# An audio tower on one core: relative scores open the first attention's score bank, router logits become columns of the second attention, new stage orders

### What does this kernel compute?

```python
def _L0_tok_ref(x, ...):      # depthwise conv of 7 taps, pointwise conv, relu, max over pairs: 62 tokens
    y = jnp.real(jnp.fft.fft2(h))
    return (y - mu) * jax.lax.rsqrt(var + EPS) * gamma + beta
def _L0_attn_ref(x, ...):     # 8 heads, keys of 64, values of 96
    content = jnp.einsum('bhtk,bhsk->bhts', q + r_w_bias[None, :, None, :], k)
    rel = jnp.einsum('bhtk,rhk->bhtr', q + r_r_bias[None, :, None, :], r_k)
    rel = relative_shift(rel)
    attn = jax.nn.softmax(content + rel, axis=-1)
    ...
def _L0_ffn_ref(x, ...):      # rmsnorm, 8-bit activations, ternary weights, silu(gate) * up
def _L1_attn_ref(x, ...):     # 12 heads of 16, 3 key heads, rotary positions
    ...
    return out @ Wo.T
def _L1_ffn_ref(x, ...):      # 8 experts of 512, the best one per token
    route = jax.nn.softmax(hidden_states @ router_w + router_b, axis=2)
    ...
h = _L0_tok_ref(x, ...)
h = h + _L0_attn_ref(_layernorm(h), ...)
h = h + _L0_ffn_ref(_layernorm(h), ...)
h = h + _L1_attn_ref(_layernorm(h), ...)
h = h + _L1_ffn_ref(_layernorm(h), ...)
```

### What does the change do?

Bank a1: the identity product with the shifted relative scores starts the bank's sum, and queries times keys are added behind it. Router: 8 columns are put to the second attention's input and output projections, so that its residual carries the logits, scaled by a new GpSimd product `deviation`; the router's own transpose, copy and products go. The second block of a transposed row now holds channels 64 to 191 on 128 partitions (it held 128 to 191 on 64), so one copy of 128 x 256 takes the place of two or three. The channel DFT takes two products in place of three, the input's transposes three in place of four. All five engines get new stage orders.

```diff
 def a_scores(m):
-    after_previous(pe, a_yread, m)
     for hp in range(HP):
         for b in range(2):
-            mm(pa1[...], qw[...], kBD[...], start=hp == 0, stop=False)
+            last = mm(pa1[...], qw[...], kBD[...], start=False, stop=hp == HP - 1)
+    last.then_inc(a_s, 1)
 def a_add_relative(m):
     pe.wait_ge(a_rel, 32 * m + 32)
+    after_previous(pe, a_yread, m)
-    mm(pa1[...], ident[:, :], rel_skew[...], start=False).then_inc(a_s, 1)
+    mm(pa1[...], ident[:, :], rel_skew[...], stop=False)
 def t_dft(m):
     mm(pt[:, 0:D], hT[:, 0:2, :]..., c_dft[:, 0, :], stop=False)
-    for b in range(2):
-        mm(pt[b * TP:(b + 1) * TP, 0:D], hT[:, 2, :], c_dft[:, 1 + b, :], start=False).then_inc(t_z, 1)
+    mm(pt[:, 0:D], hT[:, 2:4, :]..., c_dft[:, 1, :], start=False).then_inc(t_z, 1)
 def copy_rows(dst, src, sig):
-    copy(dst[:, 0, :], src[:, 0:P])
-    copy(dst[0:KB, 1, :], src[0:KB, P:2 * P]).then_inc(sig, 1)
+    copy(dst[:, :, :].rearrange("p a b -> p (a b)"), src[:, 0:2 * P]).then_inc(sig, 1)
 def b_project(m):
-    last = mm(pb0[:, 0:QKV1], b_xT[:, kt, :], c_wqkv1[:, kt, :], ...)
+    last = mm(pb0[:, 0:QKV1 + NE], b_xT[:, kt, :], c_wqkv1[:, kt, :], ...)
 def b_output(m):
-    last = mm(pb0[:, 0:D], oT1[:, kt, :], c_wo1[:, kt, :], ...)
+    last = mm(pb0[:, 0:D + NE], oT1[:, kt, :], c_wo1[:, kt, :], ...)
-def r_transpose(m):
-    ...
-def r_route(m):
-    ...
 def scale_and_shift(k):
     ...
+    if k == "f":
+        pool.tensor_tensor(out=deviation[:, :], in0=var[k][:, :], in1=rstd[k][:, :],
+                           op=ALU.mult).then_inc(deviation_ready, 1)
     pool.tensor_tensor(out=shift[k][:, :], in0=neg_mean[k][:, :], in1=rstd[k][:, :], ...)
 def b_rotate(m):
+    dve.wait_ge(deviation_ready, m + 1)
+    c.mark(v.tensor_scalar(res_b[:, D:D + NE], pb0[:, QKV1:QKV1 + NE], deviation[:, :], None, ALU.mult))
     c.mark(v.tensor_tensor(rot_c[:, :, :], qk, ...))
-    c.mark(v.tensor_tensor(rot_s[:, :, 0:hd], ...))
-    c.link(v.tensor_tensor(rot_s[:, :, hd:HD], ...))
+    c.link(v.tensor_tensor(rot_s..., halves[:, :, ::-1, :], ...))
 def r_choose(m):
-    c.link(v.tensor_tensor(lg[:, :], pa0[:, LG:LG + NE], c_rb[:, :], ALU.add))
+    c.link(v.scalar_tensor_tensor(lg[:, :], res_m[:, D:D + NE], rstd["b"][:, :], c_rb[:, :], ALU.mult, ALU.add))
 overlapped(sp, (
-    (2, a_skew), (0, t_load_x)))
+    (3, a_skew), (0, t_load_x)))
 overlapped(pe, (
-    (3, a_project), (5, b_transpose), (4, a_output), (5, b_project), (3, a_relative), (2, t_pointwise),
-    (5, b_transpose_qk), (3, a_project_v), (4, f_transpose_x), (5, b_scores), (4, f_project_up),
-    (4, f_project_gate), (3, a_scores), (6, r_transpose), (3, a_add_relative), (2, t_dft), (6, r_route),
-    (5, b_probs_transpose), (2, t_dft_seq), (3, a_probs_transpose), (5, b_values), (3, a_values),
-    (5, b_transpose_o), (6, r_rank), (4, f_transpose_y), (1, t_transpose), (5, b_output),
-    (3, a_transpose_heads), (2, a_transpose), (4, f_down)))
+    (5, f_down), (7, r_rank), (3, a_project), (5, b_transpose), (4, a_output), (5, b_project),
+    (3, a_relative), (2, t_pointwise), (5, b_transpose_qk), (3, a_project_v), (4, f_transpose_x),
+    (5, b_scores), (4, f_project_gate), (4, f_project_up), (2, t_dft), (3, a_add_relative),
+    (3, a_scores), (5, b_probs_transpose), (2, t_dft_seq), (3, a_probs_transpose), (5, b_values),
+    (3, a_values), (5, b_transpose_o), (1, t_transpose), (4, f_transpose_y), (5, b_output),
+    (2, a_transpose), (3, a_transpose_heads)))
 overlapped(act, (
-    (5, b_copy_probs), (3, a_copy_probs), (4, f_round_y), (5, b_copy_o), (6, r_expo), (4, f_copy_y),
-    (1, t_copy_x), (2, a_normalise_in), (3, a_copy_heads_hi), (2, a_copy_x), (1, t_middle_tap),
-    (3, a_copy_heads_lo), (4, b_normalise_in), (4, b_copy_x), (2, a_copy_k), (4, b_copy_v),
-    (2, a_copy_rel_odd), (3, f_normalise_in), (2, a_copy_rel_even), (2, a_bias_qw), (3, f_round_x),
-    (4, b_copy_q), (5, r_keep), (3, f_copy_x), (2, a_copy_v1), (2, a_copy_v0), (5, r_normalise_in),
-    (3, f_tanh_gate), (1, t_relu), (5, r_copy_x), (4, b_expo), (3, f_square_y), (1, t_copy_z), (2, a_expo)))
+    (4, f_tanh_gate), (3, a_copy_v0), (5, b_expo), (3, a_copy_v1), (2, t_copy_z), (4, f_square_y),
+    (3, a_expo), (5, b_copy_probs), (6, r_keep), (3, a_copy_probs), (4, f_round_y), (5, b_copy_o),
+    (2, a_normalise_in), (6, r_expo), (4, f_copy_y), (1, t_copy_x), (2, a_copy_x), (3, a_copy_heads_hi),
+    (1, t_middle_tap), (3, a_copy_heads_lo), (4, b_normalise_in), (2, a_copy_k), (4, b_copy_x),
+    (4, b_copy_v), (5, r_normalise_in), (2, a_copy_rel_even), (2, a_copy_rel_odd), (3, f_normalise_in),
+    (2, a_bias_qw), (4, b_copy_q), (3, f_round_x), (3, f_copy_x), (1, t_relu)))
 overlapped(dve, (
-    (4, f_residual), (1, t_convolve_1), (2, a_bias_q), (1, t_convolve_2), (3, a_residual), (4, b_rotate),
-    (3, f_gain_x), (3, f_quantise_x), (4, b_key_blocks), (1, t_pool), (4, b_max_scores), (3, f_silu),
-    (2, a_max_scores), (3, f_gain_y), (5, r_choose), (3, f_quantise_y), (1, t_moments),
-    (5, r_choose_one), (4, b_normalise), (1, t_norm), (2, a_normalise), (5, r_slots), (4, b_residual)))
+    (6, r_slots), (1, t_convolve_1), (2, a_bias_q), (1, t_convolve_2), (3, a_residual), (4, b_rotate),
+    (3, f_gain_x), (5, r_choose), (3, f_quantise_x), (4, b_key_blocks), (1, t_pool), (5, r_choose_one),
+    (4, b_max_scores), (3, f_silu), (2, a_max_scores), (3, f_gain_y), (1, t_moments), (3, f_quantise_y),
+    (1, t_norm), (4, b_normalise), (2, a_normalise), (4, b_residual), (3, f_residual)))
 overlapped(pool, (
-    (5, b_scale), (3, a_scale), (3, f_inv_sqrt_x), (2, a_keep), (3, f_dequant_x), (3, f_inv_sqrt_y),
-    (1, t_inv_sqrt), (3, f_dequant_y), (1, t_scale), (5, r_scatter), (3, f_scale)))
+    (5, f_inv_sqrt_x), (5, f_dequant_x), (5, f_inv_sqrt_y), (4, a_keep), (3, t_inv_sqrt),
+    (5, f_dequant_y), (3, t_scale), (5, f_scale), (7, r_scatter), (6, b_scale), (4, a_scale)))
```

More of the change, by code:

```diff
@@ L91, in audio_tower @@
                 wq0, wk0, wv0, wo0, bo0, rk_feat, wrk, bias_q, w_in, g_in, w_out, g_out,
-                wqkv1, wo1, rope, blocks, ident_in, router_w, router_b, w1, w2, w3, tri, real, prefer, region, steps, tokens, earlier, out):
-    LG, RK, TT = 2 * P + 32, 2 * P, 2 * P + 16
+                wqkv1, wo1, wo1_back, rope, blocks, ident_in, router_w, router_b, w1, w2, w3, tri, real, prefer, region, steps, tokens, earlier, out):
+    RK, TT = 0, 16
     routed = nc.dram_tensor("routed", ((NE + 1) * CAP, ROW), FP32).ap()
@@ L137, in audio_tower @@
         c_wpw = lp("c_wpw", [P, 3, D])
-        c_dft = lp("c_dft", [P, 3, D])
+        c_dft = lp("c_dft", [P, 2, D])
         c_dft_seq = lp("c_dft_seq", [P, 3, P])
@@ L141, in audio_tower @@
         c_beta = lp("c_beta", [P, D])
-        x_tok = lp("x_tok", [SEQ, 2, D])
+        x_tok = lp("x_tok", [SEQ, 2 * D])
         xT_lo = lp("xT_lo", [P, 2, XW])
@@ L147, in audio_tower @@
         pooled = lp("pooled", [P, 3, T])
-        hT = lp("hT", [P, 3, TP])
+        hT = lp("hT", [P, 4, TP])
         z_sb = lp("z_sb", [P, D])
@@ L161, in audio_tower @@
         a_in = lp("a_in", [P, D])
-        res_a, res_f, res_b, res_m = (lp(f"res_{k}", [P, D]) for k in "afbm")
+        res_a, res_f = (lp(f"res_{k}", [P, D]) for k in "af")
+        res_b, res_m = (lp(f"res_{k}", [P, D + NE]) for k in "bm")
         hold_a = lp("hold_a", [P, D])
@@ L195, in audio_tower @@
         f_yqT = lp("f_yqT", [P, HID0 // P, P], BF16)
-        c_wqkv1 = lp("c_wqkv1", [P, KT, QKV1])
-        c_wo1 = lp("c_wo1", [P, KT, D])
+        c_wqkv1 = lp("c_wqkv1", [P, KT, QKV1 + NE])
+        c_wo1 = lp("c_wo1", [P, KT, D + NE])
+        c_wo1_back = lp("c_wo1_back", [P, KT, D])
+        rw_centred = lp("rw_centred", [P, KT, NE])
         c_rope = lp("c_rope", [P, 2, HD])
@@ L294, in audio_tower @@
             "heads_done", "heads_ready", "heads_transposed", "oT_ready", "y_done", "y_read", "out_ready"))
-        (r_xpose, r_xTr, r_l, r_max, r_sum, r_onehot, r_ranked, r_read, r_slot, r_scattered) = (sem(f"r_{k}") for k in (
-            "transposed", "xT_ready", "logits_done", "max_ready", "exp_sum_ready", "chosen", "ranks_done", "ranks_read",
+        deviation_ready = sem("deviation_ready")
+        (r_max, r_sum, r_onehot, r_ranked, r_read, r_slot, r_scattered) = (sem(f"r_{k}") for k in (
+            "max_ready", "exp_sum_ready", "chosen", "ranks_done", "ranks_read",
             "slots_ready", "scattered"))
@@ L351, in load_weights @@
         def load_weights(queue, es, landed):
-            for part, src, r in ((0, w1, slice(0, KB)), (1, w2, slice(KB, P))):
-                queue.dma_start(w_sb[:, es, part, :], src[es, 0:P, :].rearrange("e p n -> p e n")).then_inc(landed, 16)
-                queue.dma_start(w_sb[r, es, 2, :], src[es, P:D, :].rearrange("e p n -> p e n")).then_inc(landed, 16)
+            for part, src, rows, r, rest in ((0, w1, slice(0, P), slice(KB, P), slice(P, D)),
```

(113 more changed lines are left out.)

93 lines of the change are left out of this document (41 added, 52 removed).

### Where does the old version spend its time?

How to read it: one execution, slowest core, us unless ns; L and a number is a source line. 1 busy time by engine, 2 the same in 40 slices (tenths; PEclk the granted TensorE clock), 3 DMA queues, 4 the chain that set the end, 5 groups by cost and what they waited for, 6 DMA issues and landing times.

```text
span 1143.6 us, 31757 instructions
## 1 busy us (share of the span) xinstructions
PE 1027.4 (90%) x9690; PEld 782.2 (68%) x9723; DVE 823.1 (72%) x2769; ACT 767.0 (67%) x2257; POOL 392.9 (34%) x1193
## 2 busy tenths in 40 slices
PE   3769989999999999999999999999999888999995
PEld 2546666766676666666766666767666677888884
DVE  2547878888888887888888888888887554555553
ACT  2447878877788878887888888878787532333331
POOL 2013333444344433333434434443344211222222
PEclk9989999999999999999999999999999999999999
DMA  6361111111111111111111111111111550122221
GB/s 228 115 174 35 35 42 40 47 40 40 40 40 40 51 47 40 49 46 41 40 40 40 40 40 40 47 40 40 40 42 41 138 175 29 54 61 59 59 58 38
DMA packets 75316, 67.29 MB, mean 59 GB/s; under 512 B 39373, under 2 KB 64752, under 8 KB 75152
## 3 DMA queue, kind: packets, MB, share of 16 engines
q1 hardware_dynamic: 65856, 51.16, 15.4%
q0 software_dynamic: 3680, 9.38, 2.3%
q10 hardware_dynamic: 5744, 6.29, 2.0%
HBM read 36.57 MB, written 30.53 MB: 59 GB/s over the span
## 4 chain that ended last, share of the span: by engine, by line
PE 41%; issue 21%; DMA 11%; DVE 11%; ACT 8%; POOL 3%; SPq 3%; POOLq 1%; DVEq 0%; ACTq 0%
PE bank_a L611 23%; DMA rel_skew<-rel_scores 6%; PE bank_b L611 5%; DMA rel_scores<-rel_tok 5%; PE bank_t L611 5%; PE bank_a L614 4%; PE bank_b L614 3%; ACT a_xT L960 2%; DVE o L1346 2%; PE bank_f L611 1%; DVE res_a L1316 1%; SPq L436 1%; ACT rel_tok L960 1%; ACT f_sq L1140 1%; ACT p L1167 1%
## 5 line engine op out<-in xcount | busy, mean ns | idle before, releaser
L1270 DVE SCALAR_TENSOR_TENSOR conv_lo<-xT_lo,c_taps,conv_lo 128x248 f32<-128x248 f32 x192 | 90.3, 470 | 29.0 <-ACT conv_hi L1011 29.0
L611 PE MATMUL bank_a<-a_xT,c_wq 64*128 64x128 f32 (+1 forms) x512 | 75.2, 289 | 17.8 <-ACT a_xT L960 17.8
L1215 ACT ACTIVATE e_tanh<-bank_a 128x512 f32<-128x512 f32 x34 | 20.3, 597 | 99.8 <-PE bank_a L611 99.8
L611 PEld LDWEIGHTS bank_a<-a_xT,c_wq 64*128 64x128 f32 (+1 forms) x512 | 63.0, 192 | 29.2 <-issue 19.6
L526 POOL TENSOR_TENSOR var_y<-ssq_y,c_eps 128x1 f32<-128x1 f32 x32 | 10.6, 331 | 198.8 <-ACT f_sq L1140 198.8
L611 PE MATMUL bank_a<-e_xT,w_now 128*128 128x128 f32 x544 | 68.8, 280 | 6.9 <-DVE e_gate L1574 1.4
L611 PE MATMUL bank_a<-c_wv,a_xT 64*64 64x384 f32 (+1 forms) x512 | 74.1, 503 | 0.7 <-ACT rel_tok L960 0.7
L611 PEld LDWEIGHTS bank_a<-e_xT,w_now 128*128 128x128 f32 x544 | 63.3, 191 | 15.9 <-issue 13.2
L611 PE MATMUL bank_a<-a_xT,c_wk 64*128 64x128 f32 (+1 forms) x512 | 70.0, 283 | 0.0
L611 PE MATMUL bank_a<-c_wo,oT 128*128 128x192 f32 x384 | 67.8, 326 | 0.0
L1274 DVE SCALAR_TENSOR_TENSOR conv_hi<-xT_hi,c_taps,conv_hi 128x124 f32<-128x124 f32 x192 | 65.4, 341 | 0.0
(11 more groups left out here) (270 smaller groups left out, 3130.0 us busy)
## 6 DMA issues: line engine op xcount, KB each, us to landing
rel_scores<-rel_tok SPq DMA_DIRECT2D x32, 492.0 KB, 2.6
rel_skew<-rel_scores SPq DMA_DIRECT2D x64, 124.0 KB, 3.1
x_tok<-in_x SPq DMA_DIRECT2D x32, 187.5 KB
routed<-pad_rows SPq DMA_DIRECT2D x8, 579.0 KB, 5.9
e_rest<-routed SPq DMA_DIRECT2D x34, 97.0 KB, 2.0
e_tok<-routed SPq DMA_DIRECT2D x34, 96.0 KB, 2.0
w_sb<-in_w ACTq DMA_DIRECT2D x2, 1152.0 KB, 11.9
w_sb<-in_w ACTq DMA_DIRECT2D x2, 1024.0 KB, 6.6
```

The source lines that it names most:

```text
L611: return nc.tensor.matmul(dst, lhsT, rhs, start=start, stop=stop)
L1215: nc.scalar.activation(e_tanh[:, :], pa0[:, :], ACT.Tanh, scale=0.5).then_inc(e_tanhr, 1)
L1270: c.mark(v.scalar_tensor_tensor(conv_lo[:, :, :], xT_lo[:, :, k:k + PAIRS], c_taps[:, 0, k:k + 1], conv_lo[:, :, :], ALU.mult, ALU.add))
```

### How fast was the old version?

| | |
|---|---|
| time, median of 3 | 1147.58 us |
| the profiled execution's span | 1143.6 us |
| TensorE busy | 1027.4 us, 90% |
| VectorE busy | 823.1 us, 72% |
| ScalarE busy | 767.0 us, 67% |
| GpSimd busy | 392.9 us, 34% |

### Faster or slower?

The kernel now needs 1.0% less time.

The kernel after takes 1135.65 us (median of 4 runs, 1134.3 to 1136.99) against 1147.59 us: a ratio of 0.9897, with a 95% interval of 0.9872 to 0.9923. That is 12 us faster, not the 35 us forecast.

What follows compares the result with a forecast made beforehand. The prediction took TensorE to bound the 32-tile loop: 1.2 us of removed work less 0.1 us of waits saves 1.1 us per tile, 35 us in all, giving 1112 us, range 1093 to 1138.

Steps and rivals of the forecast that it cites:

- the 35 us forecast: Whole kernel: 1.1 us saved in each of 32 tiles, 35 us in all, giving 1112 us.
- TensorE bounds the loop: Loop over 32 tiles: TensorE is the limit, busy 253.55 of 270 us, idle about 1.6 us per turn.
- The work removed, 1.2 us per tile: TensorE per tile: router's transpose 0.44 us, routing's four multiplies 0.47 us, two of six channel DFT multiplies 0.30 us.
- The waits, taken as cancelling: TensorE per tile: a longer wait for shifted scores against the transposed input's hidden wait, with 0.1 us left over.
- The wait for the shifted relative scores: TensorE, product bringing in shifted scores: reached some 0.85 us earlier, so its wait of 0.54 us grows.
- The wait of 0.55 us for the transposed input: TensorE ahead of the query projection: this transpose now precedes that of the heads, which hides the copy.
- the wide range that was given: Whole kernel's time: 1093 to 1138 us around the predicted 1112 us.
- One more GpSimd operation ahead of the second attention's normalisation: Slower case: with the new orders opens 0.7 us of waits, transfer costs 0.85 us per tile; near 1159 us; slower 0.13.
- One turn had been read as 27.3 us: Loop over the tiles: one turn takes about 27.3 us, of which TensorE stands idle about 1.6 us.
- The experts' steps: Expert stage behind the loop: stays as it was before the change.

### Why was the prediction wrong?

**The main cause.** The turn of the loop is set by a ring of waits across the engines, not by the sum of TensorE's work, and what shortened it was the new stage orders (with the order within bank a1 that goes with them). With the old orders and the rest of the change in place (the work taken from TensorE, and the new GpSimd product `deviation`) the kernel took 1157.7 us (1.0073 of the kernel before) and 27.43 us per turn, more than the 27.06 us of before; with the new orders on top it took 1135.65 us (0.9897) and 26.59 us. One place in the new orders held a further gain back: GpSimd makes `hold_a`, the sum that the first attention's residual starts from, late; VectorE waits 0.63 us for it in each turn, and moving that one stage ahead brought the kernel to 1124.03 us (0.9772) and 26.18 us per turn. Which of the other moves brought how much was not tried, nor the new orders without the removed work.

**"TensorE bounds the loop": the step that failed.** The prediction read this from the busy share, 253.55 of 270 us, and took every saved microsecond of TensorE as a saved microsecond of the turn. With half of the first attention's value projection left out of the kernel before, TensorE had 0.74 us less to do, and the turn (one turn with a fallen clock set aside) fell by 0.15 us. With the same half left out of the kernel after it had 0.81 us less to do, and the turns at full clock stayed at 26.57 us: TensorE's wait behind that stage grew from 0.86 to 1.68 us.

**The work removed, 1.2 us per tile: right.** By the busy time from 400 to 670 us TensorE's work per turn fell from 25.4 us (253.55 / 270 x 27.06) to 24.3 us with the old orders (239.23 / 270 x 27.43), 1.1 us, and to 23.8 us with the new ones (241.58 / 270 x 26.59), 1.6 us. The turn fell by 0.47 us.

**The waits, taken as cancelling: the term of the sum that was off.** They were to cost 0.1 us more per turn. TensorE's idle time rose by about 1.1 us, from 1.65 us per turn (27.06 less 25.4) to 2.8 us (26.59 less 23.8). Three new waits, 2.32 us in all, were not foreseen, since only the two waits that the old orders had were looked at. All three are for operands that hang on VectorE: the feed-forward's quantised input, the first attention's probabilities, the second attention's heads.

The wait for the shifted relative scores was to grow from 0.54 us; it vanished behind one of the new waits. TensorE now waits 0.86 us for the quantised input at an earlier place of its list; with one convolution tap less on VectorE that wait fell to 0.21 us, and one of 0.25 us for the scores came back. The wait of 0.55 us for the transposed input was to go, and it went. The gain lies there: from the feed-forward's last product to the transpose for the second attention's projection, the stretch that held this wait, TensorE took 4.28 us before and takes 3.72 us after, while the rest of the mean turn, which holds nearly all of the removed work, took 22.8 us before and takes 22.9 us after. By this account the 0.47 us are not a part of the 1.2 us that the prediction counted on: the kernel got faster and its time lies inside the wide range that was given, but by another way than the one forecast.

**One more GpSimd operation ahead of the second attention's normalisation** was named as a danger. With the old orders GpSimd's steps there, from `var_f` to the shift, grew from 1.14 to 1.58 us, and TensorE waited 1.12 us behind them. With the new orders the way from the residual `res_b` on VectorE to the normalised `b_in` on ScalarE takes 2.52 us (521.05 to 523.57), about as before the change (2.49 us) and not 3.04 us as with the old orders.

**The turn and the ends.** One turn had been read as 27.3 us; the mean is 27.06 us. The pipeline's fill, left out of the sum, costs 3.2 us more, for a reason that no run shows. The experts' steps stayed as forecast, within 1.0 us.

### What carries over to other kernels?

When every engine runs a fixed list and waits for the others, a busy share of 94% doesn't make an engine the limit: leave out some of its work at one place and see whether the turn moves, before work is taken from it for the turn's sake. Follow the waits around the loop; each small result that is sent off by one engine and awaited by the same engine a little later is a link, and moving a stage so that other work stands in between can bring more than removed work: here one stage of GpSimd, 0.63 us of waiting, brought 0.41 us per turn, where 0.81 us less of TensorE's work brought nothing. A limit that has been found may have another close behind it: with 0.65 us taken from VectorE the turn fell by 0.35 us.

### What did the runs show of the hardware?

Less work made the kernel slower through TensorE's clock. With half of the value projection left out of the kernel after, 12 of 20 turns took about 27.75 in place of 26.57 us, with a granted clock of 0.94 of full in the mean of the turn; the other 8 had 1.00, as all 20 of the kernel after. In one of the longer turns the clock fell to 0.66 over 5 us, which mixes its two levels of 2.4 and 1.2 GHz, after 5 us with TensorE busy for 3.28, a wait of 1.68 us among them. The Trainium skill, "TensorE: Matmul & The Clock Gate", Part 1, says that "the default state is throttled, and activity releases the throttle". The trace agrees as far as that the clock fell behind TensorE's long wait; but the same wait stands in the turns that kept the full clock.

GpSimd's additions and products of 128 x 1 values took different times. With the old orders and the removed work, three of the four between 531.10 and 532.98 us of GpSimd's timeline took 0.30 to 0.33 us and the fourth 0.19 us, all while VectorE ran its convolution; the same steps of the kernel before took 0.18 to 0.19 us, the first two of them around the end of a wait of VectorE, the last beside the convolution. The Trainium skill, "SBUF — State Buffer", section "SBUF: two separate sides", says that VectorE, with two inputs in SBUF, and GpSimd share a pair of ports, and that the one that comes second is held up. The rows of 0.30 us and more agree with that, while those of 0.19 us beside the convolution show no such hold; no run isolated it.
